# Float32 output product, one solve a group -> half-word output products in rows, one solve for two groups

### Which function is being tuned?

```python
def _gn(v, G=32, eps=1e-05):          # normalise groups of 4 channels, per sample
    ...
    return ((g - m) / jnp.sqrt(s + eps)).reshape(v.shape)

def _zca_forward(x, weight, bias, groups=16):      # 16 groups of 8 channels
    ...
    mu = jnp.mean(xf, axis=1, keepdims=True)
    xg = (xf - mu).reshape(G, c, M)                 # M = 32 * 56 * 56
    cov = jnp.einsum('gim,gjm->gij', xg, xg) / M + EPS * jnp.eye(c)
    e, v = jnp.linalg.eigh(cov)
    proj = jnp.einsum('gik,gk,gjk->gij', v, jax.lax.rsqrt(e), v)
    xw = jnp.einsum('gij,gjm->gim', proj, xg).reshape(C, M)
    out = xw * weight + bias
    ...

x = x + _zca_forward(_gn(x), weight, bias)
```

### What does the change do?

The high and low words are made in rows before the turn: ScalarE casts 784 columns of the normalised rows at a time to the high word, VectorE subtracts to get the low word, and both lie side by side in a new ring `hl_ring`. A pair of half words is turned as one float32, and ScalarE copies the turned pairs out of PSUM. The output product is three float16 products (high matrix by high words, high matrix by low words, low matrix by high words) in place of one of float32; its matrix is divided by a factor `tau`, which `finish` multiplies back. One solve of 16 x 16 blocks serves two groups. The input has a ring of 4 tiles, the half words one of 10 tiles; the loads for group g + 2 are issued at the end of GpSimd's work on group g.

```diff
-RING = 7
+PAIRS = GROUPS // 2
+PG = 2 * CG
+X_TILES, HL_TILES = 4, 10
...
-BN_AT = [2 * b for b in range(TILES * BN_CHUNKS)]
-STAT_DVE_AT = [28, 29, 30, 31, 31, 32]
-STAT_PE_AT = [28, 30]
-ROOT_AT = 31
+MASK_OPS = 4
+
+
+
+BN_AT = [2 * b - SLOTS for b in range(TILES * BN_CHUNKS)]
+STAT_DVE_AT = [0, 1, 2, 3, 3, 4]
+STAT_PE_AT = [0, 2, 6]
+TAU_AT = 6
+ROOT_AT = 3
+HIGH_AT = [5 + (3 * a) // 2 for a in range(SPLITS)]
+LOW_LAG = 1
 QUAD_AT = [9 + 2 * q for q in range(QUADS)]
-COPY_LAG, LOW_LAG, GRAM_LAG = 1, 2, 4
+COPY_LAG, GRAM_LAG = 1, 3
 GRAM_READ_AT = QUAD_AT[-1] + GRAM_LAG + 1
-HOP_AT = [GRAM_READ_AT, GRAM_READ_AT + 1] + [GRAM_READ_AT + 2 + (5 * k) // 4 for k in range(HOPS - 2)]
-READ_LAG = 0
-APPLY_AT = [HOP_AT[-1] + 2 + 2 * c for c in range(APPLY_CHUNKS)]
+SOLVE = SLOTS + GRAM_READ_AT
+HOP_AT = [SOLVE, SOLVE + 1] + [SOLVE + 2 + (5 * k) // 4 for k in range(HOPS - 2)]
+TAIL_AT = [HOP_AT[-1], HOP_AT[-1] + 4]
+LOW_MATRIX_LAG = 1
+APPLY_AT = [HOP_AT[-1] + 3 + 2 * c for c in range(APPLY_CHUNKS)]
 FINISH_LAG = 1
 FIRST_LOADS = 2
-LOAD_AHEAD = 3
-LAST = GROUPS + 3
+LAST = (GROUPS + 4) * SLOTS + 20
...
-        ring = sb("ring", [P, RING, TILES, HW])
+        x_ring = sb("x_ring", [P, X_TILES, HW])
+
+        hl_ring = sb("hl_ring", [P, HL_TILES, HW, 2], F16)
         hl_t = sb("hl_t", [P, 3, 4 * P, 2], F16)
...
+            def load(g, s):
+
+                t = TILES * g + s
+                if t >= X_TILES:
+                    wait_apart(pool, low_ready, SPLITS * (g - 2) + SPLIT_TILE * (s + 1))
+                for m in range(2):
+                    for a in range(2):
+                        lo = a * HALF + m * (HALF // 2)
+                        pool.dma_start(x_tile(g, s)[lo:lo + HALF // 2, :],
+                                       x_dram[g, s, a, m * CG:(m + 1) * CG]).then_inc(x_landed[t % X_TILES], 16)
...
+                wait_apart(pool, tau_inverted, g + 1)
+                nc.gpsimd.tensor_tensor(ratio[:, g], scale[:, g], rec_tau[:, g], ALU.mult).then_inc(mask_ready, 1)
+                wait_apart(pool, mask_ready, MASK_OPS * g + 2)
+                for s in range(TILES):
+                    nc.gpsimd.tensor_scalar(own_part[:, g % 4, s], k_("ident"), ratio[:, g, s:s + 1], None,
+                                            ALU.mult).then_inc(mask_ready, 1)
...
+            for g in range(GROUPS):
+                wait_apart(pool, stat_step, STAT_OPS * (g + 1))
+                for a in range(SPLITS + 1):
+                    if a < SPLITS:
+                        normalise(g, a)
+                    if a - 1 in POOL_HIGH:
+                        high_part(g, a - 1)
+                    if a < MEAN_OPS:
+                        mean_of_channels(g, a)
+                    if a == SPLITS:
+                        if g == 0:
+                            pool.wait_ge(wb_ready, 1)
+                        weigh_mask(g)
+                for s in range(TILES):
+                    if g + 2 < GROUPS:
+                        load(g + 2, s)
...
-            def low_words(g, q):
-                dve.wait_ge(high_ready, QUADS * g + q + 1)
-                rows, cols = (P, 4 * P) if q < QUADS - 1 else (REST, TILES * P)
-                hl = hl_t[0:rows, q % 3, 0:cols]
-                nc.vector.tensor_tensor(hl[:, :, 0], ps_turn[0:rows, q % 2, 0:cols], hl[:, :, 1],
+            def invert_tau(g):
+                dve.wait_ge(tau_copied, g + 1)
+                nc.vector.reciprocal(rec_tau[:, g], tau[:, g]).then_inc(tau_inverted, 1)
+
+            def low_part(g, a):
+                s, b = divmod(a, SPLIT_TILE)
+                if a in POOL_HIGH:
+                    dve.wait_ge(pool_high_ready, len(POOL_HIGH) * g + POOL_HIGH.index(a) + 1)
+                else:
+                    by_act = sum(c not in POOL_HIGH for c in range(SPLITS))
+                    dve.wait_ge(high_ready, by_act * g + sum(c not in POOL_HIGH for c in range(a + 1)))
+                px = slice(b * SPLIT, (b + 1) * SPLIT)
+                hl = hl_tile(g, s)[:, px]
+                nc.vector.tensor_tensor(hl[:, :, 0], x_tile(g, s)[:, px], hl[:, :, 1],
                                         ALU.subtract).then_inc(low_ready, 1)
...
+            def tail(g):
+                v, u = divmod(g, 2)
+                wait_apart(dve, mask_ready, MASK_OPS * (g + 1))
+                dve.wait_ge(solve_mm, HOPS * (v + 1))
+                own = s_root[u][:, CG * u:CG * u + CG]
+                spread = own.rearrange("p (a c) -> p a c", c=GN).unsqueeze(2).broadcast_to([P, 2, SAMPLES, GN])
+                nc.vector.tensor_tensor(by_sample(pb[:, u]), spread, by_sample(w_mask[:, g % 4]),
+                                        ALU.mult).then_inc(tail_step, 1)
+                nc.vector.tensor_tensor(rmu[:, u], own, mu[:, u, CG * u:CG * u + CG], ALU.mult).then_inc(tail_step, 1)
+                if g >= 2:
+                    wait_apart(dve, a_hi_ready, g - 1)
+                dve.wait_ge(tail_step, TAIL_OPS * g + 2)
+                for s in range(TILES):
+                    nc.vector.scalar_tensor_tensor(out=a_mat[:, u, s], in0=pb[:, u],
+                                                   scalar=rec_tau[:, g, s:s + 1], in1=own_part[:, g % 4, s], op0=ALU.mult,
+                                                   op1=ALU.add).then_inc(tail_step, 1)
+                nc.vector.tensor_reduce(pmu[:, g:g + 1], rmu[:, u], AX.X, ALU.add).then_inc(tail_step, 1)
+
+            def low_matrix(g):
+                dve.wait_ge(a_hi_ready, g + 1)
+                nc.vector.tensor_tensor(a_lo[:, g % 3].rearrange("p s c -> p (s c)"),
+                                        a_mat[:, g % 2].rearrange("p s c -> p (s c)"),
+                                        a_hi[:, g % 3].rearrange("p s c -> p (s c)"),
+                                        ALU.subtract).then_inc(a_lo_ready, 1)
...
-            def high_words(g, q):
+            def copy_tau(g):
+
+                act.wait_ge(tau_mm, g + 1)
+                nc.scalar.activation(tau[:, g], s_tau, ACT.Copy, scale=0.125).then_inc(tau_copied, 1)
+
+            def high_part(g, a):
+                s, b = divmod(a, SPLIT_TILE)
+                t = TILES * g + s
+                if t >= HL_TILES:
+                    act.wait_ge(out_stored[t % HL_TILES], 32 * (t // HL_TILES))
+                act.wait_ge(y_ready, SPLITS * g + a + 1)
+                px = slice(b * SPLIT, (b + 1) * SPLIT)
+                nc.scalar.copy(hl_tile(g, s)[:, px, 1], x_tile(g, s)[:, px]).then_inc(high_ready, 1)
+
+            def copy_turned(g, q):
                 act.wait_ge(turned, QUADS * g + q + 1)
-                n = QUADS * g + q
                 before = q - 3 if q >= 3 else max(b for b in range(QUADS) if b % 3 == q % 3) - QUADS
-                if n >= 3 and QUADS * g + before >= 0:
+                if QUADS * g + before >= 0:
                     act.wait_ge(gram_done, QUADS * g + before + 1)
                 rows, cols = (P, 4 * P) if q < QUADS - 1 else (REST, TILES * P)
-                nc.scalar.copy(hl_t[0:rows, q % 3, 0:cols, 1], ps_turn[0:rows, q % 2, 0:cols]).then_inc(high_ready, 1)
+                nc.scalar.copy(words(hl_t[0:rows, q % 3, 0:cols]), ps_turn[0:rows, q % 2, 0:cols]).then_inc(turn_copied, 1)
 
             def finish(g, k):
                 s, b = divmod(k, PIECE_TILE)
                 chunks = PIECE_CHUNKS[s][b]
                 hi = (PIECE_LAST[k] + 1 - APPLY_TILE * s) * APPLY
                 act.wait_ge(applied, APPLY_CHUNKS * g + PIECE_LAST[k] + 1)
-                dst = ring[:, g % RING, s, hi - chunks * APPLY:hi].rearrange("p (b c) -> p b c", c=APPLY)
+                dst = words(hl_tile(g, s)[:, hi - chunks * APPLY:hi]).rearrange("p (b c) -> p b c", c=APPLY)
                 bank = 2 * (k % 2)
                 nc.scalar.activation(dst, ps_apply[:, bank:bank + chunks, 0:APPLY], ACT.Identity,
-                                     bias=fin_add[:, g, s:s + 1], scale=1.0).then_inc(out_ready, 1)
-
-            def read_hop(g, k):
+                                     bias=fin_add[:, g, s:s + 1], scale=tau[:, g, s:s + 1]).then_inc(out_ready, 1)
...
+            def high_matrix(g):
+                act.wait_ge(tail_step, TAIL_OPS * g + 4)
+                if g >= 3:
+                    act.wait_ge(applied, APPLY_CHUNKS * (g - 2))
+                nc.scalar.copy(a_hi[:, g % 3].rearrange("p s c -> p (s c)"),
+                               a_mat[:, g % 2].rearrange("p s c -> p (s c)")).then_inc(a_hi_ready, 1)
...
-                    wait_apart(pe, low_ready, n - 1 if q >= 1 else n)
-                pe.wait_ge(y_ready, SPLITS * g + SPLIT_TILE * s + (end - 1) // SPLIT + 1)
+                    wait_apart(pe, turn_copied, n - 1 if q >= 1 else n)
+                pe.wait_ge(low_ready, SPLITS * g + SPLIT_TILE * s + (end - 1) // SPLIT + 1)
...
-                    ins = nc.tensor.transpose(cols, ring[:, g % RING, t, px:px + rows], k_("ident"))
```

(170 more changed lines are left out.)

175 lines of the change are left out of this document (89 added, 86 removed).

### What does the profiler show before the change?

How to read it: one execution, slowest core, us unless ns; L and a number is a source line. 1 busy time by engine, 2 the same in 40 slices (tenths; PEclk the granted TensorE clock), 3 DMA queues, 4 the chain that set the end, 5 groups by cost and what they waited for, 6 DMA issues and landing times.

```text
span 548.6 us, 11518 instructions
## 1 busy us (share of the span) xinstructions
PE 452.0 (82%) x4324; PEld 311.1 (57%) x4324; DVE 346.3 (63%) x932; ACT 277.7 (51%) x593; POOL 212.7 (39%) x324
## 2 busy tenths in 40 slices
PE   1277888988888988888888888888888898889883
PEld 0165756665665656666565656566565666566331
DVE  1897676776768586766768586767767685544100
ACT  0052335555655655555555655555555655555452
POOL 9369072360808153361808163351806060420000
PEclk9995569999999999999999999999999999999997
DMA  7974236284765829294765839293854434243758
GB/s 273 420 278 157 80 112 177 75 340 124 270 202 177 295 71 342 69 349 114 279 191 187 285 82 337 63 356 107 296 175 119 118 95 117 62 116 85 176 160 252
DMA packets 15990, 103.98 MB, mean 190 GB/s; under 512 B 7488, under 2 KB 7488, under 8 KB 7872
## 3 DMA queue, kind: packets, MB, share of 16 engines
q1 hardware_dynamic: 5696, 51.84, 31.8%
q0 software_dynamic: 10240, 51.40, 26.7%
HBM read 51.84 MB, written 51.38 MB: 188 GB/s over the span
## 4 chain that ended last, share of the span: by engine, by line
PE 79%; DVE 9%; issue 4%; ACT 4%; DMA 1%; POOL 1%; ACTq 0%; DVEq 0%; POOLq 0%
PE ps_apply L553 37%; PE ps_turn L570 17%; PE ps_small L553 14%; PE ps_gram L553 9%; DVE bn L338 2%; PE ps_stat L553 2%; ACT yuz L508 2%; DVE mv L344 2%; DMA ring<-in_x_dram 1%; DVE hl_t L384 1%; DVE yuz L393 1%; ACT zx L508 1%; ACT ring L502 1%; DVE pp L419 1%; DVE g_masked L389 1%
## 5 line engine op out<-in xcount | busy, mean ns | idle before, releaser
L292 POOL TENSOR_SCALAR ring<-ring,y_mul,y_add 128x784 f32<-128x784 f32 x128 | 127.7, 1003 | 269.0 <-DVE y_add L377 267.7
L553 PE MATMUL ps_apply<-ring,a_mat 128*128 128x448 f32 x448 | 226.5, 591 | 1.6 <-ACT ring L502 1.1
L491 ACT CAST hl_t<-ps_turn 128x512 f16<-128x512 f32 (+1 forms) x208 | 146.1, 702 | 69.8 <-PE ps_turn L570 69.6
L384 DVE TENSOR_TENSOR hl_t<-ps_turn,hl_t 128x512 f16<-128x512 f32 (+1 forms) x208 | 146.4, 704 | 30.6 <-ACT hl_t L491 26.1
L570 PEld LDWEIGHTS ps_turn<-cst,ring 128*128 128x128 f32 (+1 forms) x800 | 102.9, 146 | 86.0 <-issue 76.8
L338 DVE BATCH_NORM_STATS2 bn<-ring 128x6 f32<-128x448 f32 x224 | 134.4, 605 | 11.3 <-DMA ring<-in_x_dram 11.3
L570 PE MATMUL ps_turn<-cst,ring 128*128 128x128 f32 (+1 forms) x800 | 130.4, 287 | 6.5 <-DVE hl_t L384 3.5
L502 ACT ACTIVATE ring<-ps_apply,fin_add 128x448 f32<-128x448 f32 (+1 forms) x160 | 123.8, 776 | 8.9 <-PE ps_apply L553 8.5
L553 PEld LDWEIGHTS ps_gram<-hl_t 128*128 128x128 f16 (+1 forms) x1600 | 77.9, 100 | 15.1 <-DVE hl_t L384 7.4
L553 PE MATMUL ps_gram<-hl_t 128*128 128x64 f16 (+1 forms) x1600 | 85.0, 196 | 1.3 <-DVE hl_t L384 1.3
L419 DVE SCALAR_TENSOR_TENSOR pp<-ps_small,cst 8x16 f32<-8x16 f32 x112 | 18.2, 162 | 95.2 <-PE ps_small L553 95.2
(11 more groups left out here) (61 smaller groups left out, 202.3 us busy)
## 6 DMA issues: line engine op xcount, KB each, us to landing
ring<-in_x_dram POOLq DMA_DIRECT2D x128, 392.0 KB, 7.1
out_dram<-ring SPq DMA_DIRECT2D x62, 784.0 KB, 7.9
out_dram<-ring SPq DMA_DIRECT2D x2, 448.0 KB, 7.0
out_dram<-ring SPq DMA_DIRECT2D x2, 336.0 KB, 5.5
cst<-const_dram SPq DMA_DIRECT2D x1, 444.0 KB
wb<-in_L_conv_weight_dram SPq DMA_DIRECT2D x1, 0.5 KB
wb<-in_L_conv_bias_dram SPq DMA_DIRECT2D x1, 0.5 KB
```

The costliest lines, as they stand in the source:

```text
L292: nc.gpsimd.tensor_scalar(y, y, y_mul[:, g, s:s + 1], y_add[:, g, s:s + 1], ALU.mult, ALU.add).then_inc(y_ready, 1)
L384: nc.vector.tensor_tensor(hl[:, :, 0], ps_turn[0:rows, q % 2, 0:cols], hl[:, :, 1], ALU.subtract).then_inc(low_ready, 1)
L491: nc.scalar.copy(hl_t[0:rows, q % 3, 0:cols, 1], ps_turn[0:rows, q % 2, 0:cols]).then_inc(high_ready, 1)
L553: return nc.tensor.matmul(out_, lhsT, rhs, start=start, stop=stop, skip_group_check=True)
```

### What were the times without the change?

| | |
|---|---|
| median time of two runs | 552.99 us |
| the profiled execution's own time | 550.41 us |
| its span | 548.6 us |
| TensorE busy with products | 452.0 us, 82% |
| TensorE loading weights (overlaps) | 311.1 us, 57% |
| VectorE busy | 346.3 us, 63% |
| ScalarE busy | 277.7 us, 51% |
| GpSimd busy | 212.7 us, 39% |
| chain that ended last: output products / turns / small products | 37% / 17% / 14% |
| HBM read, written | 51.84 MB, 51.38 MB |

### What was expected?

TensorE bound the kernel before; ScalarE was to become the limit. At 28.3 us a group, 16 x 1.7 = 27 us saved, less about 8 us given back at the end, gives 534 us, 8 times in 10 between 508 and 564.

### Did it help?

Change in run time: +6.9%.

The kernel became slower: 602.83 us in the median of eleven runs (587.85 to 611.22), against 552.5 us for the kernel before (547.49 to 560.26, ten runs on the same chips). The ratio is 1.069, with a 95% interval of 1.063 to 1.075.

A forecast was written before the change was run, and what follows sets the result against it.

The forecast's parts named there:

- keeps its load: VectorE, per group: eight wide subtractions in place of thirteen, its load unchanged.
- closed loop of four input tiles: Late loads close a two-period loop; ScalarE queueing lengthens periods to 31 us, about 575 us; slower by over 2%: 0.22.
- The steady sum: Steady stretch: 28.3 us a group against 30 us, 16 x 1.7 = 27 us saved.
- three half-word passes of 0.63 us a chunk: Output product on TensorE: 448 columns take about 0.63 us against 0.95 us; fourteen chunks save 4.5 us a group.
- a solve shared by two groups: Solve's small products on TensorE: one solve for two groups halves 4.3 us, less for wider blocks: 2 us.
- TensorE down to about 20 us: TensorE's busy time per group falls from 26.7 us to about 20 us.
- ScalarE at 25 to 27 us as the limit: ScalarE per group: 16.7 us before; eight added casts, 8 us, and fewer solve copies make it the limit.
- Both final groups stand uncovered: about 8 us given back: End of kernel: the last pair is applied after one late solve, costing about 8 us.

### Why was the prediction wrong?

The forecast was 534 us, with 508 to 564 us as the range; the kernel took 602.8 us in the median, and by the ratio of the runs, 1.069, it is 6.9% slower than the kernel before.

**The step that failed** was that VectorE "keeps its load", eight wide subtractions a group in place of thirteen, and with it, unsaid, that GpSimd's work costs what it did. The count was right, and by itself one such subtraction takes 1.0 us, so that eight are no more load than thirteen of 0.70 us. But the subtraction used to take one operand from PSUM, and after the change it takes both from SBUF, at the time when GpSimd normalises. Then the two engines keep each other out: `normalise`, GpSimd's widest operation, went from 1,003 to 1,296 ns, the subtraction from 1.0 to 1,286 ns in the mean, and four subtractions stood for 5.4 us behind five `normalise` in a row.

**The main cause of the slowdown** is this holding up. With the subtraction replaced by an operation of the same length that reads one tensor in SBUF, and nothing else changed, the kernel took 547.7 us, 2% less than the kernel before by the ratio of the runs; with an operation that reads two other SBUF tensors it took 585 us, with `normalise` at 1,389 ns. What it costs depends on the input ring: with four tiles the exchange is worth 8.9% (ratios of 1.069 and 0.980), with five tiles and earlier loads 2.1% (1.018 and 0.997). GpSimd's four larger operations (`normalise`, the mask and the two products with constants) together went from 159 us of busy time with the one-source operation to 238 us with the subtraction, 4.9 us a group.

The Trainium skill, on the page "SBUF — State Buffer", section "Who interferes with whom", says that a VectorE instruction with two SBUF inputs contends with a GpSimd instruction that reads SBUF, and that on trn2 `tensor_reduce` never does. The runs agree on both: 1,296 and 1,389 ns for `normalise` beside two-input operations, 1,007 ns beside the reduction.

**The rival that came true in part.** The forecast named as the strongest other side the closed loop of four input tiles, load, landing, statistics and normalising, and priced it at 31 us a period and 575 us. The loop was real: VectorE waited 62.8 us for input, against 11.3 us before. But it was put down to queueing on ScalarE; it was GpSimd that made it long. A ring of five tiles with earlier loads cut the waits to 10.9 us and the time to 562.8 us, still 1.8% above the kernel before. The one-source operation alone cut them to 14.8 us with the ring left at four, and both edits together gave 552.6 us, no better, though there another two-input subtraction of VectorE, of the low matrix, was held for 3.25 us five times. No run shows the ring short for a GpSimd that is not held.

**The steady sum came out near, in part by luck.** The forecast took 28.3 us a group: three half-word passes of 0.63 us a chunk, a solve shared by two groups, TensorE down to about 20 us, and ScalarE at 25 to 27 us as the limit. With the one-source operation the fifteen periods (from the first `normalise` of one group to that of the next) took 427.7 us, 28.5 us a group. The parts fit less well. The three passes took 0.59 to 0.70 us at the full granted clock, but 1.12 to 1.23 us at the lower level, and in one pair of groups of that kernel TensorE was busy for 25.1 us a group (21.64 and 28.50 us, at a granted clock of 0.81 and 0.90). ScalarE was busy for 24.2 us a group there, but it was not the limit: it held 16% of the chain of waits that ended last, TensorE 49%. So a period near the forecast came from another limit than the one forecast. In the profile of the kernel after the change a period took 32.9 us, and 43 of the 56 us that this profile lost lie there. The two profiles are fifteen times 4.4 us apart, 66 us; by the ratios the two kernels are about 49 us apart. The kernel with the one-source operation gained 22 us in the fifteen periods (450.2 less 427.7).

**The end was mis-sized.** "Both final groups stand uncovered: about 8 us given back" was 13 us: from the last group's first `normalise` to the end, 74.7 us became 87.9 us, and it was 84 to 89 us in the profiles of all four edited kernels. In the end stretch the granted clock was 0.75, against 0.95 before, and the product of a chunk took 1.23 us in much of it instead of 0.59.

**What stays open.** TensorE's mean granted clock fell from 0.963 to 0.798. It is no explanation of the slowdown as a whole, since the one-source kernel was faster than the kernel before at 0.847, but a period with a solve was 32.8 us at 0.90 and 37.4 us at 0.77 in two of the edited kernels, and no run changed the clock alone. Why the operation on two other SBUF tensors was never held for 5 us, as the real subtraction was, is not settled either.

### What carries over to other kernels?

When an operation of VectorE moves from PSUM to SBUF operands, look at what GpSimd does at that moment: a two-input operation with both inputs in SBUF cost both engines about 30% here, though each was far from full. Price an operation with the neighbours it will run beside, not from its old row. And where a ring is just long enough, ask which engine issues its loads and behind what work; a slow-down there goes round the loop.

### What did the runs show of the hardware?

The unexpected thing was the length of a hold. A VectorE operation of 1.0 us was open for 5.39 us while GpSimd ran five operations back to back at full speed (4.89 us for the five); in other periods it was GpSimd whose five operations took 7.67 us. With both edits in, the low-matrix subtraction, 0.45 us by itself, was open for 3.25 us beside four `normalise`. And not only long operations are hit: `e_dr`, 128 by 32 elements, took 1,148 ns on GpSimd after the change and 354 ns beside the one-source operation.
